# A transformer block on one core: the preparation in quarters of the channels, weight halving and coefficients moved, and a rearranged last batch

### Which function is being tuned?

```python
# S4D: h = 2 Re( sum_n Cc[c,h,n] exp(dtA[h,n] * l) ), l = 0..1023
dt = exp(log_dt);  A = -exp(inv_A_real) + 1j * A_imag;  dtA = A * dt[:, None]
Cc = B * C * (exp(dtA) - 1.0) / A
h = 2.0 * einsum('chn,hnl->chl', Cc, exp(dtA[:, :, None] * arange(1024))).real
# attention, 32 heads of 32, causal, rotary positions
x = layernorm(h);  q, k, v = rotary(x @ wq.T), rotary(x @ wk.T), x @ wv.T
h = h + softmax(mask(q k / sqrt(32))) v @ wo.T
# feed-forward: rows quantised to int8, weights int8
x = layernorm(h);  iscale = max|x| / 127;  q8 = clip(round(x / iscale), -127, 127)
h = h + (q8 @ w8) * iscale * wscale + bias
```

### What does the change do?

The tables are made for a quarter of the channels ahead of the first chunk, and the other three quarters between the products of the chunks. The exponential of the decay and the coefficients are computed on VectorE and not on GpSimd. Whole weight tiles of the first three matrices are split within the preparation (ScalarE the high part, GpSimd a multiplication by the scale and the low part), and the row sums and the scale of the output matrix are taken there too. Seven and not five of the 16 chunks leave their two factors unsummed. In batch 0 the rows are normalised, split and transposed in halves, issued ahead of the loads of the output and feed-forward weights. In the last batch the second half of the outputs has a buffer of its own, wave 7 of the softmax comes earlier, the feed-forward of batch 14 runs its halves in the other order, and the quantisation, its transposition, the feed-forward and the store go in halves.

```diff
-                return q % 3 != 2
+                return q % 2 == 1 or q == NCH - 2
 
...
+            EARLY_ABS = 14
+            OUT_STEP = 5
+
+            def step_abs(q):
+
+                if q < OUT_STEP:
+                    return range(EARLY_ABS + 2 * q, EARLY_ABS + 2 * q + 2)
+                return range(3 * NA + q - OUT_STEP, 3 * NA + q - OUT_STEP + 1) if q < OUT_STEP + NA else ()
+
+            def step_tiles(q):
+
+                start = 2 + 3 * (q // 2) + 2 * (q % 2)
+                return range(start, min(start + 2 - q % 2, 3 * NA))
+
+            SCALED_AT = {0: 0, 3: 1, 7: 2, NCH - 1: 3}
...
+                for j in range(3 * NA):
+                    scale_, dst = scaled_tile(j)
+                    pool.wait_ge(tile_high, j + 1)
+                    chain(pool.tensor_scalar(staged(j), staged(j), scale_, None, ALU.mult))
+                    pool.tensor_tensor(dst[:, :, 1], staged(j).rearrange("p (f n) -> p f n", f=2), dst[:, :, 0],
+                                       ALU.subtract).then_inc(tile_low, 1)
...
+                def decay_step():
+
+                    k, r, p = col(0), col(1), col(2)
...
+                def coefficients():
+
+                    sine_, half_ = col(4), col(5)
+                    dve.wait_ge(small_sin, 2)
+                    dve.wait_ge(plain_rdy, 1)
+                    dve.reciprocal(col(15), col(15))
+                    tt(col(3), sine_, col(13), ALU.mult)
+                    chain(tt(col(0), half_, half_, ALU.mult))
...
+                first_angles(0)
+                chain(dve.tensor_scalar(col(4), frac, ROUND, None, ALU.add))
+                stt(col(3), col(4), ROUND, frac, ALU.subtract, ALU.subtract).then_inc(small_rdy, 1)
+                decay_step()
+                dve.wait_ge(frac_rdy, 1)
+                second_angles(0)
+                dve.wait_ge(frac_rdy, 2)
+                block_angles(0)
+                coefficients()
+                step_tables(0)
+                block_tables(0)
...
+                    p = q // CP + 1
+                    if p < PARTS:
+                        if q % CP == 0:
+                            first_angles(p)
+                            second_angles(p)
+                            block_angles(p)
+                        if q % CP == 1:
+                            step_tables(p)
+                        if q % CP == 2:
+                            block_tables(p)
+                    if q in SCALED_AT:
+                        scale(SCALED_AT[q])
...
+                def highs(js):
                     for j in js:
-                        scale_, dst = scaled_part(j, 0)
-                        act.activation(staged(j)[:, 0:HALF], staged(j)[:, 0:HALF], ACT.Copy, scale=scale_).then_inc(first_scaled, 1)
-                        act.wait_ge(first_scaled, j + 1)
+                        scale_, dst = scaled_tile(j)
+                        if j % NA == 0:
+                            act.wait_ge(scale_rdy, j // NA + 1)
                         if j >= AHEAD:
-                            act.wait_ge(first_low, j - AHEAD + 1)
-                        act.activation(dst[:, 0], staged(j)[:, 0:HALF], ACT.Copy).then_inc(first_high, 1)
+                            act.wait_ge(tile_low, j - AHEAD + 1)
+                        act.activation(dst[:, :, 0], staged(j).rearrange("p (f n) -> p f n", f=2), ACT.Copy,
+                                       scale=scale_).then_inc(tile_high, 1)
...
+                absolutes(range(4, EARLY_ABS))
                 copied(0)
                 copied(1)
-                absolutes(range(12, 16))
+                highs(range(2))
...
+                    for g in range(q * GP, (q + 1) * GP):
+                        evacuate(g)
+                        if g % GP == 0:
+                            if q + 2 < NCH:
+                                copied(q + 2)
+                            if q % CP == 0 and q // CP + 1 < PARTS:
+                                sines(q // CP + 1)
+                        first = g % GP == 0
+                        absolutes(step_abs(q)[:1] if first else step_abs(q)[1:])
+                        highs(step_tiles(q)[:1] if first else step_tiles(q)[1:])
...
+                        if h == 3 and q:
+                            sums(step_abs(q - 1))
...
+        def output_halves(b, hf):
+
+            return qs[:, 0] if (b, hf) == (LAST, 1) else osp[:, hf]
...
+        FFN_ORDER = [(0, 1)] * NB
+        FFN_ORDER[LAST - 1] = (1, 0)
+        last_scale = coef[:, 4:5]
...
-            return {3: W_OUT[0:3], 4: W_OUT[3:6], 5: W_OUT[6:8]}.get(w, ())
+            return W_OUT[w:w + 1] if w < 6 else W_OUT[6:] if w == 6 else ()
...
+            def first_normed_turned(hf):
+
+                for part, made in enumerate((first_x_high, first_x_low[hf])):
+                    sp.wait_ge(made, hf + 1 if part == 0 else 1)
+                    sp.dma_start_transpose(xt[:, part, 4 * hf:4 * hf + 4], hs_(xs[:, part], hf)).then_inc(first_x_turned[hf], 16)
...
+            def last_quantised_turned(hf):
+
+                sp.wait_ge(last_q8[hf], 1)
+                sp.wait_ge(f_full, 2 * LAST)
+                sp.dma_start_transpose(q8t[:, 4 * hf:4 * hf + 4], hs_(q8, hf)).then_inc(last_q8_turned[hf], 16)
+
+            def last_stored(hf):
+
+                sp.wait_ge(last_out[hf], 1)
+                sp.dma_start(hs_(out[LAST], hf), hs_(stream(LAST), hf)).then_inc(stored, 16)
...
+            for hf in range(2):
+                first_normed_turned(hf)
+            load_kernel(1)
...
+                if b == LAST:
+                    dve.wait_ge(q8_turned, 16 * LAST)
+                    for hf in range(2):
+                        linked(dve.tensor_scalar(hs_(tmp, hf), hs_(tmp, hf), quant[:, 2:3], ROUND, ALU.mult, ALU.add), 5 * b + 5 + hf)
+                        dve.tensor_scalar(hs_(q8, hf), hs_(tmp, hf), ROUND, None, ALU.subtract).then_inc(last_q8[hf], 1)
+                    return
...
-            second_lows(range(2))
...
+            dve.wait_ge(coef_rdy, 6)
+            first_normed()
+            first_normed_low()
             queries_rotated(0, 0)
-            second_lows(range(NA, 2 * NA))
             keys_rotated(0, 0)
-            second_lows(range(2 * NA, 3 * NA))
 
             for i in range(NB):
                 for w in range(WAVES):
...
-                        if w == 2:
-                            out_scale()
                         out_lows(out_tiles(w))
...
-            ffn_out(LAST - 1, 0)
+            dve.tensor_copy(last_scale, quant[:, 1:2]).then_inc(coef_rdy, 1)
+            dve.wait_ge(coef_rdy, 7)
             ffn_out(LAST - 1, 1)
-            dve.wait_ge(out_rdy, LAST)
             residual_normed(LAST)
             row_largest(LAST)
             quantise(LAST)
+            ffn_out(LAST - 1, 0)
             ffn_out(LAST, 0)
             ffn_out(LAST, 1)
...
-            second_highs(range(2))
-            normed_high(0)
-            act.wait_ge(coef_rdy, 5)
-            second_highs(range(2, NA))
+            for hf in range(2):
+                act.wait_ge(first_x_rdy, hf + 1)
+                act.activation(hs_(xs[:, 0], hf), hs_(kl, hf), ACT.Copy).then_inc(first_x_high, 1)
+            act.wait_ge(coef_rdy, 6)
             queries_sine(0, 0)
             queries_high(0, 0)
-            second_highs(range(NA, 2 * NA))
             keys_sine(0, 0)
             keys_high(0, 0)
-            second_highs(range(2 * NA, 3 * NA))
 
...
-                        if w < 2:
-                            out_absolutes(W_OUT[4 * w:4 * w + 4])
                         out_highs(out_tiles(w))
-                    if w == 5:
+                    if w == 5 and i < LAST:
                         outputs_high(i, 0)
...
+            for hf in FFN_ORDER[LAST - 1]:
+                pe.wait_ge(op_taken, 2 * LAST + 2 - hf)
+                ffn(LAST - 1, hf)
+            for part in range(2):
+                pe.wait_ge(last_q8_turned[part], 16)
                 for hf in range(2):
-                    if b < LAST:
-                        pe.wait_ge(op_taken, 2 * LAST + 2 - hf)
-                    else:
-                        pe.wait_ge(f_taken, 2 * (LAST - 1) + hf + 1)
-                    ffn(b, hf)
+                    if part == 0:
+                        pe.wait_ge(f_taken, 2 * LAST - hf)
+                    ffn(LAST, hf, range(4 * part, 4 * part + 4))
```

More of the change, by code:

```diff
@@ L167, in tb @@
                 return s12.enter_context(nc.sbuf_tensor(name, shape, dt))
+            PARTS = 4
+            HP, CP = H // PARTS, NCH // PARTS
+            GP = HC // 4
+            U, W, PT, RT = range(4)
             xr, xi = tb("xr", [P, H, NB]), tb("xi", [P, H, NB])
@@ L271, in _ @@
                     sp.dma_start(k_dram[:, 4 * g:4 * g + 4, :], kst[:, g % 2]).then_inc(k_stored[g % 2], 16)
-                    if g in (11, 19, 27):
-                        rows_loaded(g // 8 - 1)
+                    q = g // GP
```

(98 more changed lines are left out.)

450 lines of the change are left out of this document (205 added, 245 removed).

### What does the profiler show before the change?

The page is one execution under the profiler, slowest core; times in us unless marked ns, Lnnn a source line. Parts: engine busy times, 40 slices in busy tenths (PEclk is TensorE's granted clock), DMA queues, the critical chain, the costliest instruction groups (busy, mean ns, idle before and its releaser), DMA issues.

```text
span 1092.5 us, 18960 instructions
## 1 busy us (share of the span) xinstructions
PE 916.0 (84%) x7117; PEld 479.4 (44%) x7136; DVE 706.5 (65%) x1308; ACT 481.2 (44%) x1053; POOL 464.7 (43%) x566
## 2 busy tenths in 40 slices
PE   1148786385779999999999999999999999999844
PEld 0017785132334544444444445444444444444411
DVE  7486785365756676767676666757676666767434
ACT  5543457266444434444354534444444444344410
POOL 5800134213445444454554554444554554444321
PEclk9979889588789999999999999999999999999968
DMA  9501222713357666474757576664747576574621
GB/s 352 201 20 59 80 76 96 231 29 59 67 111 135 126 122 126 98 155 78 154 101 142 112 135 118 120 131 101 146 100 146 114 136 122 121 131 83 136 48 49
DMA packets 334139, 127.49 MB, mean 117 GB/s; under 512 B 288736, under 2 KB 323296, under 8 KB 333792
## 3 DMA queue, kind: packets, MB, share of 16 engines
q1 hardware_dynamic: 334048, 126.28, 52.8%
HBM read 38.16 MB, written 16.78 MB: 50 GB/s over the span
## 4 chain that ended last, share of the span: by engine, by line
PE 63%; DVE 6%; DMA 5%; ACT 3%; POOL 2%; issue 2%; SPq 1%; ACTq 0%
PE pj L1200 53%; PE pj L1269 5%; PE sc L1249 2%; DMA xt<-xs 1%; DMA ot<-osp 1%; DVE wt L993 1%; PE ops L1261 1%; ACT pr L1116 1%; PE ops L1263 1%; PE ops L1262 1%; POOL psp L789 1%; DMA pt<-psp 1%; SPq L696 1%; DMA kt<-qs 1%; DMA q8t<-osp 1%
## 5 line engine op out<-in xcount | busy, mean ns | idle before, releaser
L1200 PE MATMUL pj<-wt,xt 128*128 128x512 f16 x2304 | 523.4, 385 | 28.6 <-DMA xt<-xs 28.0
L1200 PEld LDWEIGHTS pj<-wt,xt 128*128 128x128 f16 x2304 | 220.7, 99 | 289.4 <-DMA xt<-xs 25.3
L789 POOL TENSOR_TENSOR psp<-pr,psp 128x512 f16<-128x512 f32 x128 | 153.9, 1202 | 346.8 <-ACT psp L1120 346.8
L1116 ACT ACTIVATE pr<-sc,negmax 128x128 f32<-128x128 f32 x512 | 145.8, 369 | 317.0 <-DVE negmax L941 317.0
L1200 PE MATMUL pj<-wt,ot 128*128 128x512 f16 x768 | 176.4, 387 | 7.6 <-DMA ot<-osp 7.6
L937 DVE TENSOR_TENSOR sc<-sc,cst 128x512 f32<-128x512 f32 x128 | 88.0, 688 | 85.3 <-PE sc L1249 85.2
L1200 PEld LDWEIGHTS pj<-wt,ot 128*128 128x128 f16 x768 | 74.0, 99 | 95.7 <-issue 9.2
L939 DVE TENSOR_REDUCE negmax<-sc 128x4 f32<-128x512 f32 x128 | 88.5, 691 | 4.4
L789 POOL TENSOR_TENSOR qs<-qr,qs 128x512 f16<-128x512 f32 x64 | 73.3, 1157 | 27.2 <-ACT qs L1097 19.9
L1120 ACT ACTIVATE psp<-pr 128x512 f16<-128x512 f32 x128 | 80.6, 630 | 4.7 <-DMA pt<-psp 0.7
L150 PE MATMUL ps_m<-ring,ones 128*128 128x512 bf16 x46 | 19.8, 531 | 67.1 <-ACT ring L144 67.1
(11 more groups left out here) (184 smaller groups left out, 1253.6 us busy)
## 6 DMA issues: line engine op xcount, KB each, us to landing
k_dram<-kst SPq DMA_DIRECT2D x32, 256.0 KB, 2.0
kl<-k_dram SPq DMA_DIRECT2D x16, 512.0 KB, 4.3
hb<-k_dram SPq DMA_DIRECT2D x15, 512.0 KB, 4.6
out<-hb SPq DMA_DIRECT2D x15, 512.0 KB, 3.2
wt<-in_L_attn_wq SPq DMA_DIRECT2D x8, 512.0 KB, 7.1
wt<-in_L_attn_wk SPq DMA_DIRECT2D x8, 512.0 KB, 16.7
wt<-in_L_attn_wv SPq DMA_DIRECT2D x8, 512.0 KB, 15.5
wt<-in_L_attn_wo SPq DMA_DIRECT2D x6, 512.0 KB, 6.5
```

Of the source, the lines that this page charges most:

```text
L789: pool.tensor_tensor(out_, full, high, ALU.subtract).then_inc(done, 1)
L1116: last = act.activation(pr[:, g % 2, j], sc[:, w % 4, j], ACT.Exp, bias=negmax[:, w, j:j + 1])
L1200: last = pe.matmul(pj[:, bank], a(k), wt[:, m, k, hf, part], start=(k, n) == (0, 0), stop=(k, n) == (NA - 1, 2))
```

### What were the times without the change?

| what | before |
|---|---|
| median of three runs | 1092.33 us (1090.37 to 1093.82) |
| the profiled execution's own time | 1094.36 us |
| its span | 1092.5 us |
| PE, busy | 916.0 us (84%) |
| DVE, busy | 706.5 us (65%) |
| ACT, busy | 481.2 us (44%) |
| POOL, busy | 464.7 us (43%) |
| mean granted clock of TensorE | 0.942 |

### What happened to the run time?

The kernel now needs 3.3% less time.

The changed kernel takes 1055.3 us (1053.69 to 1056.83), the kernel before 1092.34 us (1090.37 to 1093.82), each the median of four executions. The ratio is 0.9672, with a 95% interval of 0.9646 to 0.9697: 37 us less. The profiled execution took 1056.83 us with a span of 1055.0 us; in it PE was busy 923.5 us, DVE 727.5, ACT 464.3 and POOL 531.6, at a mean granted clock of 0.952.

What follows compares the result with a forecast made beforehand. The prediction took preparation, batch 0 and tail to set the end, with TensorE full and unchanged between them. Savings of 11 + 5 + 20 + 11 = 47 us gave 1045 us, range 1028 to 1064.

Steps and rivals of the forecast that it cites:

- four terms: The forecast savings: preparation 11, start of batch 0 5, batch 0 20 and tail 11 us, 47 us in sum.
- The preparation, forecast 11 us earlier: Stage where VectorE makes factors for TensorE: predicted to end near 169 us, about 11 us earlier.
- first factor forecast near 38 us: Preparation: quarter tables and coefficients on VectorE were to start the first factor near 38 us, in place of 68.6.
- The stretch from there to the last factor: Preparation, first to last factor: VectorE's work of 121 us, TensorE's close to that, so some 130 us.
- The terms of products, sums and scales: VectorE in the preparation: 64 products and nine sums, 84 us at 1.13 us a product; four scales, 7 us.
- the tables of the last three quarters: VectorE in the preparation: making three quarters of the tables between products was to take 30 us.
- the strongest way to a slower kernel: GpSimd's two passes per weight tile, should they take 8 us: preparation some 55 us longer, kernel about 1100; slower 0.04.
- The start, forecast 5 us: Start of batch 0: transpositions of normalised rows, halved and issued before the weight loads, save about 5 us.
- Batch 0, forecast 20 us: Weight-tile halving, output-matrix row sums and scale leave ScalarE's and VectorE's queues: 20 of 25 idle TensorE us back.
- The tail, forecast 11 us: End of the kernel: about 7 us from a separate output buffer and 4 more from feed-forward order and halves.
- The buffer of its own for the last outputs: Tail: the last outputs no longer wait for the transposed q8 sharing their buffer and go about 7 us earlier.
- the feed-forward order and the halves: Tail: reordering batch 14's feed-forward and running the last one in halves give 4 us more.

### Why the forecast of 1045 us was ten too fast

The forecast was 1045 us (1028 to 1064) with faster at 0.94; it came to 1055.3 us, 37 us faster than before. The direction and the range held; of the four terms, one was lost whole and the other three added up to more than forecast.

**Main cause.** The 37 us come from three places behind the preparation: batch 0, rid of the row sums and the scale of the output matrix (14.0 us from its first scores to those of batch 1; putting sums and scale back, with the tiles where they then must stand, gave 73.3 us for that stretch in place of 59.9, and 73.9 before), the last batch (14.2 us) and the transpositions issued ahead of the weight loads (9.8 us before the first product). Put back one at a time, the three made the kernel 8.6, 6.7 and 5.6 us slower, 20.9 us in all. The rest of the gain is read from the stretches of the two profiles, and no run isolates it. The preparation with its quarters of tables gave nothing in sum, since GpSimd's splitting of whole weight tiles beside it ate the gain: with the second half-columns split in batch 0 again the kernel took 1038.56 us, 16.7 us less than the changed kernel.

**The preparation, forecast 11 us earlier, came 2.9 us later.** The first half of that step was right: first factor forecast near 38 us, measured 37.3, in place of 68.6; no run takes apart what the quarters, the coefficients on VectorE and the moved row sums each gave of it. The stretch from there to the last factor was forecast at some 130 us and measured 146.0. The terms of products, sums and scales held (72.7, 11.7 and 4.7 us against 84 for the first two and 7 for the scales, and 3.2 us idle), though 73 operations at the stated 1.13 us would make 82.5 and not 84. The term that was mis-sized is that of the tables of the last three quarters: forecast 30 us, measured 54.9. It had been priced with the steps of the kernel before. Part of those ran beside GpSimd too, but beside short operations of 128 elements, and it was GpSimd that waited: an operation of 0.46 us took 2.21 us beside a VectorE step that kept its 2.29 us. Beside GpSimd's subtraction of a whole tile, 2.2 us long, it was VectorE's short steps that waited: one of 0.43 us took up to 2.3 us. With GpSimd's scaling pass left out the tables took 42.6 us (the kernel 1042.27 us), with both passes over half as many columns 38.0, and the products 72.7 us in all three. With half of GpSimd's work the preparation ended 13.9 us earlier than before the change, against 11 forecast.

The Trainium skill, "SBUF — State Buffer", section "SBUF: two separate sides", says that VectorE and GpSimd share a port pair as an exclusive lock, held for a whole instruction by whichever starts first, and that on VectorE's side it concerns operations with two SBUF inputs or in a 2-port mode. For GpSimd's subtraction the trace agrees: from the first factor to 158 us all eleven VectorE operations with two SBUF inputs that began during one, as far as the timeline shows them one by one, ended 0.3 to 0.6 us after it, and products with one input in PSUM stayed at 1.22 us. For GpSimd's multiplication, which reads SBUF as well, it does not: of 35 such operations that began during one, 30 kept their own length. There the measurement decides, and the reason is open.

The forecast named GpSimd's two passes as the strongest way to a slower kernel: some 4.6 us a tile, and a kernel of 1100 us should they take 8, through ScalarE's waits. They took 5.3 us a tile (a multiplication of 3.11 and a subtraction of 2.20), and the road was another: ScalarE lost 11.4 us waiting for GpSimd, but tables were copied in time; VectorE was slowed itself.

**The start, forecast 5 us, gave 9.8.** Order and halving had been named together, and the size was too small; the order carries nearly all of it. With the weight loads put first again the first product came 17.5 us after the start of the second block, where the changed kernel has 9.0 and the kernel before 18.8. Part of the gain is given back in the changed kernel, whose loads meet the first queries' and keys' transpositions (18.7 us from the first product to the first scores in that run, 21.9 in the changed kernel), and the net loss of that run was 5.6 us.

**Batch 0, forecast 20 us, gave 15.6** (1.6 up to its first scores, 14.0 after them). The step that failed is what was made responsible: three things were named together, the halving of 24 second halves, the row sums and the scale. The halves cost next to nothing with the rest of the change in place: with them back in batch 0, the way from the second block to the first scores of batch 1 was 93.2 us against 90.8. They fall there into a time in which weight loads hold a transposition anyway; what they cost in the kernel before, where they stood in the chain for some 7 us, was not measured. With the output tiles bunched in waves 3 to 5 again the kernel was 1.5 us slower, not clear of the noise. The sums and the scale are the gain: the chain went through absolute values and scale, and no tile could be split ahead of wave 3. The fourth group of softmax maxima began 30.3 us after the first scores before, 21.3 us in the changed kernel, 16.2 us with the tiles alone bunched again and 29.7 us with sums and scale put back as well.

**The tail, forecast 11 us, gave 14.2.** The buffer of its own for the last outputs was forecast at 7 us, and the feed-forward order and the halves at 4. From the end of the last weighting of values to the first residual of batch 15 it is 12.7 us now against 20.9 before, and with the shared buffer put back it was 20.5 us and the kernel 6.7 us slower. The rest came elsewhere than forecast: from the last scores to the last weighting, where the softmax of wave 7 was moved ahead, it was 3.3 us less; by the two chains the reordered feed-forward gave 1.6 us, the last quantisation and feed-forward in halves some 0.3 us and the store in halves 0.9; no run took these apart.

### What carries over to other kernels?

Before work is moved to an idle engine, look at which storage its operations share with those of the engine that sets the pace, and price the pacing engine's operations from rows in which both were busy with operations of the lengths and kinds that will meet. Beside short operations of GpSimd VectorE's steps kept their length here; beside passes over whole tiles they took 54.9 us in place of some 30. Work that stands in a queue where that queue waits anyway costs little: ask what a stretch would lose with the work in it before paying to move it out. What is worth moving out of a start-up stretch is what others depend on, such as one scale that every later tile needs, and not what is merely there.

### What did the runs show of the hardware that was not expected?

- Short VectorE operations with two inputs in SBUF stretched up to fivefold beside GpSimd's subtraction of two tiles (0.43 to 2.32 us at 256 elements, 0.69 to 2.50 at 512) and ended 0.3 to 0.6 us after it. Beside GpSimd's multiplication by a column of scales 30 of 35 kept their length. An operation with one tensor input grew from 0.43 to 1.22 us beside that multiplication, and those with an input in PSUM kept 1.22 us beside either. The multiplication itself took 2.84 us at least and 3.88 at most for 1024 columns.
- Which engine waits depends on the operations that meet: in the kernel before, a GpSimd operation of 0.46 us that began during a VectorE step of 2.29 us took 2.21 us, and VectorE's kept its length.
- GpSimd's multiplication of a tile by a column of scales (3.11 us on average for 128x1024) was slower than its subtraction of two tiles of that size (2.20 us).
- A transposition by DMA of a half tile took 2.5 us ahead of the weight loads and 6.0 us beside them, and one of the queries was held 6.45 us at issue beside them, 1.24 us without.
